# Attention weights turned on VectorE and normalized on GpSimd, in a fused attention and feed-forward kernel

## The chip, the cores and the metric

The kernel runs on the 8 cores of one Trainium2 chip. Each core takes 4096 of the 32768 tokens and shares nothing with the others. The time is that of the slowest core, in microseconds (us) of the device. It is 1660.09 us, the median of 3 runs (1657.82 to 1884.25).

## The reference, cut to what matters

```python
q = x @ Wq + bq                        # x: layer-normed input, D = 1024
kv = (x @ Wdown + bdown) @ Wup + bup   # latent width 256
q, k, v -> (token, 16 heads, 64)
# (the original also turns q and k of each token by the same rotary angle)
att = einsum('bthd,btgd->bthg', q, k) / 8      # per token: 16 heads against 16 heads
att = softmax(att, axis=-1)
out = einsum('bthg,btgd->bthd', att, v) @ Wout + bout
x = x + layernorm(out)
h = silu(ln(x) @ wg.T) * (ln(x) @ wu.T)        # 1024 -> 3072, int weights / 127
x = x + layernorm(h @ wd.T)
```

The attention is not over tokens: within one token, each of the 16 heads attends to the 16 heads of that same token. So the weights of a token are a 16 x 16 matrix. The rotary turn is the same for the q and the k of one token, so it falls out of their product, and the kernel leaves it out.

## The kernel before, in words

A core works through 8 tiles of 512 tokens (`NT`), first all of the attention and then all of the feed-forward part. The feed-forward weights need the memory of the attention, so the two stages do not overlap but for a few matmuls at the border.

**The attention stage.** A tile has 64 groups of 8 tokens. The 8 x 16 = 128 (token, head) pairs of a group are the 128 partitions, so the scores of a group are one 128 x 128 matmul with a mask that leaves only the pairs of the same token (8 extra rows of the contraction, 72 rows in all). Four groups are a quad: 512 columns, one bank of PSUM. A tile has 16 quads (`NQ`), and the loop runs in 16 slots a tile (`SLOTS`), one quad a slot. Two quads are an octet (`NO` = 8 a tile). The order on each engine is written out by hand: every engine runs the same loop over n = 16 T + s, does its share of the quad at hand, and calls `dense(T, s, part, ...)` (L208) twice, which names the projections of this slot: queries, keys, values and latent of tile T+1, output projection (`wout`) of tile T. An engine executes its instructions strictly in this order.

The path of a quad before the change: TensorE makes the scores (`scores`, L653) into one of 2 banks; VectorE takes the negated maximum of each row (`rowmax`, L1020); ScalarE takes the exponential into the bf16 buffer `P` (`exps`, L864, four activations of 128 x 128); TensorE transposes the 8 groups of an octet into PSUM (`turn`, L674); VectorE copies them to `PT` (`turned`, L1028); TensorE multiplies with the values (`attend`, L684): two matmuls of 64 columns a group, each with its own 128 x 128 weights out of `vz`, in which the values stand beside blocks of zeros; two more matmuls with ones give the sums Z, already spread over the partitions (L703, L704); ScalarE turns Z into 1/Z by a logarithm and an exponential (`over_z`, L876, L883 and L885); VectorE multiplies the outputs by it (`output`, L1036, L1046) into `aoT`, which `wout` (L637) reads. TensorE's `wout` waits for that multiply by the semaphore `v_o`.

**PSUM.** 8 banks: 2 for scores, one each for the transposes (`B_T`), the outputs (`B_O`) and Z (`B_Z`), and 3 as a ring for all projections (`RING`, L39, `free_ring`, L561): a projection waits until the engine that reads the bank's last content is through.

**Values.** They are made token by token (`vtm`), written to HBM (`v_d`) and read back with head and token on the partitions (`turn_v`, L300). The way back is 16 DMAs a half tile, one a head (L317), all issued from SyncE's queue, on which the loads of x stand too. Of a tile's values, parts 0 to 3 are made one tile ahead, parts 4 to 7 in the tile's own slots 0 and 1.

**Layer norms.** VectorE makes the statistics (`stats`, L946), GpSimd the inverse root by three small operations (`root`, L458), ScalarE or GpSimd applies them. After `wout`, ScalarE copies to `xm` (two buffers, L862); GpSimd's `add_x1` (L479) makes the root, applies it (L485), adds x (L489) and issues the store (L491). GpSimd also issues the seven casts of the feed-forward weights (`cast`, L470). Its order in a tile is root of the input norm, `add_x1`, and so on by turns.

**The feed-forward stage** (L761 to L795, L931 on, L1113 on) is 576 matmuls of 512 columns a tile.

The prediction speaks of these lines too: L616 (queries on TensorE) with its readers L843 (ScalarE, heads of one half) and L998 (VectorE, heads of the other half); the keys' readers L834 and L989; L807, the input norm on ScalarE; L681, the transposes of the weights; L695 and L697, the two matmuls of a group in `attend`; L647, the first matmul of an output projection, with the bias as 33 rows.

## Time and profile before

| what | us |
| --- | --- |
| median of 3 runs | 1660.09 |
| profiled execution, time | 1663.65 |
| its span on the slowest core (core 5) | 1662.1 |
| spans of the 8 cores | 1637.7 to 1662.1 |
| TensorE busy | 1525.2 (92%) |
| VectorE busy | 696.4 (42%) |
| ScalarE busy | 586.2 (35%) |
| GpSimd busy | 281.6 (17%) |

The page gives one execution on one core. "Busy" counts the time in which at least one instruction of the engine is under way; TensorE's matmuls overlap, so for its real load one reads the pitch, the start of one matmul to the start of the next. The shares are means over two stages of very different kinds; a stage is read by a view that cuts the span into stretches. A view of waits lists for each instruction what ended the idle time ahead of it. "PEclk" is the granted clock of TensorE as a share of 2.4 GHz.

### The profile page before, as it was taken

How to read it: one execution, taken by the hardware profiler on the slowest of the kernel's cores; microseconds unless marked ns; L12 is line 12 of the kernel's file. 1: busy time of each engine (PE TensorE's matmuls, PEld its weight loads, DVE VectorE, ACT ScalarE, POOL GpSimd, SP SyncE). 2: the span in 40 equal slices, each digit the busy share in tenths (PEclk: the TensorE clock that was granted, in tenths of full speed). 3: DMA queues.
4: the chain of work that ended last, by engine and by line, in shares of the span. 5: the costliest groups of instructions: out<-in, count | busy, mean ns of one | idle time of the engine just before them, and what ended most of it. 6: DMA issues, size and time to landing. Idle time of an engine off the chain costs nothing.

```text
span 1662.1 us, 25959 instructions; the slowest of 8 cores (1637.7 to 1662.1 us)
## 1 busy us (share of the span) xinstructions
PE 1525.2 (92%) x8800; PEld 731.0 (44%) x8800; DVE 696.4 (42%) x1096; ACT 586.2 (35%) x1178; POOL 281.6 (17%) x507
## 2 busy tenths in 40 slices
PE   3678898898888868999999999999999999999997
PEld 1244454444444434444444444444444444444443
DVE  5566677777677644223223223223223223323112
ACT  3465676777666753211211211211211211211111
POOL 1113434434334334001001001000000001001001
PEclk9798999999999989999999999999999999999999
DMA  8775657677685778502102102102102102101001
GB/s 248 125 117 157 135 170 155 162 158 148 176 159 155 141 230 294 214 26 89 38 15 101 39 14 102 38 13 102 39 14 89 41 24 78 49 1 66 36 1 64
DMA packets 114477, 167.20 MB, mean 101 GB/s; under 512 B 72045, under 2 KB 73069, under 8 KB 113646
## 3 DMA queue, kind: packets, MB, share of 16 engines
q1 hardware_dynamic: 107694, 127.79, 24.4%
q0 software_dynamic: 6656, 37.75, 12.3%
q8 instruction: 75, 1.23, 0.3%
q14 instruction: 52, 0.43, 0.1%
HBM read 144.55 MB, written 60.82 MB: 124 GB/s over the span
## 4 chain that ended last, share of the span: by engine, by line
PE 74%; DMA 6%; DVE 6%; SPq 4%; issue 4%; POOL 3%; ACT 2%; DVEq 0%; POOLq 0%; ACTq 0%
PE ps L769 20%; PE ps L749 20%; PE ps L783 20%; SPq L317 4%; PE ps L649 3%; PE ps L616 3%; DMA v_d<-arena 2%; DMA arena<-x 2%; DVE stat L948 1%; DMA arena<-wq_r 1%; DVE stat L949 1%; PE ps L632 1%; PE ps L592 1%; POOL arena L489 1%; DVE arena L998 1%
## 5 line engine op out<-in xcount | busy, mean ns | idle before, releaser
L769 PE MATMUL ps<-arena 128*128 128x512 bf16 x1536 | 362.8, 379 | 2.0 <-DVE arena L980 2.0
L783 PE MATMUL ps<-arena 128*128 128x512 bf16 x1536 | 362.8, 379 | 0.0
L749 PE MATMUL ps<-arena 128*128 128x512 bf16 x1536 | 335.1, 379 | 0.0
L1118 DVE SCALAR_TENSOR_TENSOR arena<-ps,arena 128x512 bf16<-128x512 f32 x192 | 132.7, 691 | 449.3 <-PE ps L783 449.0
L935 ACT ACTIVATE arena<-ps 128x512 bf16<-128x512 f32 x192 | 114.4, 597 | 473.1 <-PE ps L769 473.1
L463 POOL TENSOR_SCALAR stat<-stat 128x1 f32<-128x1 f32 x128 | 29.0, 227 | 1238.0 <-DVE stat L952 1235.5
L769 PEld LDWEIGHTS ps<-arena 128*128 128x128 bf16 x1536 | 150.2, 98 | 183.2 <-issue 2.2
L783 PEld LDWEIGHTS ps<-arena 128*128 128x128 bf16 x1536 | 150.3, 98 | 181.2
L749 PEld LDWEIGHTS ps<-arena 128*128 128x128 bf16 x1536 | 149.7, 98 | 177.9
L872 ACT ACTIVATE arena<-ps,ngmax 128x128 bf16<-128x128 f32 x512 | 145.5, 370 | 67.3 <-DVE ngmax L1025 67.3
L925 ACT ACTIVATE arena<-arena,stat 128x1024 f32<-128x1024 f32 x32 | 36.8, 1149 | 352.7 <-POOL stat L467 352.7
L616 PE MATMUL ps<-arena 128*128 128x512 bf16 x512 | 131.4, 405 | 28.8 <-ACT arena L834 19.8
L649 PE MATMUL ps<-arena 128*128 128x512 bf16 x512 | 127.7, 395 | 0.0
L1025 DVE TENSOR_REDUCE ngmax<-ps 128x4 f32<-128x512 f32 x128 | 87.8, 686 | 41.7 <-PE ps L669 39.5
L948 DVE BATCH_NORM_STATS2 stat<-ps 128x6 f32<-128x512 f32 x32 | 22.4, 699 | 181.6 <-PE ps L749 181.6
L616 PEld LDWEIGHTS ps<-arena 128*128 128x128 bf16 x512 | 50.0, 102 | 87.2 <-issue 44.0
L948 DVE BATCH_NORM_STATS2 stat<-arena 128x6 f32<-128x512 f32 x96 | 66.2, 689 | 43.1 <-DMA arena<-x 35.1
L489 POOL TENSOR_TENSOR arena<-arena 128x1024 f32<-128x1024 f32 x32 | 75.2, 2350 | 43.9 <-DMA arena<-x 38.2
L1101 DVE SCALAR_TENSOR_TENSOR arena<-ps,stat,arena 128x1024 f32<-128x1024 f32 x32 | 41.1, 1284 | 94.5 <-ACT arena L925 94.5
L465 POOL TENSOR_TENSOR stat<-stat,mhalf 128x1 f32<-128x1 f32 x128 | 72.9, 569 | 19.0
L649 PEld LDWEIGHTS ps<-arena 128*128 128x128 bf16 x512 | 46.2, 100 | 64.6 <-issue 22.3
L998 DVE TENSOR_SCALAR arena<-ps,c_bqs 64x512 bf16<-64x512 f32 x64 | 48.1, 755 | 56.6 <-PE ps L616 55.6
(68 smaller groups left out, 1389.7 us busy)
## 6 DMA issues: line engine op xcount, KB each, us to landing
arena<-x SPq DMA_DIRECT2D x64, 512.0 KB, 5.9
arena<-x_d SPq DMA_DIRECT2D x64, 512.0 KB, 4.3
x_d<-arena POOLq DMA_DIRECT2D x32, 512.0 KB, 4.7
y<-arena SPq DMA_DIRECT2D x32, 512.0 KB, 2.6
v_d<-arena SPq DMA_DIRECT2D x16, 512.0 KB, 6.5
arena<-v_d SPq DMA_DIRECT2D x256, 32.0 KB
arena<-wg_b SPq DMA_DIRECT2D x3, 2048.0 KB, 16.9
arena<-wu_b SPq DMA_DIRECT2D x3, 2048.0 KB, 17.9
```

Source lines behind the costliest of these rows:

```text
L465: e.tensor_tensor(s4[:, 14:15], s4[:, 13:14], mhalf, ALU.pow).then_inc(g_pow, 1)
L489: e.tensor_tensor(xr[:, n % 3, :], xr[:, n % 3, :], xm[:, n % 2, :], ALU.add).then_inc(g_x1, 1)
L616: mm = e.matmul(ps[:, b, :], wq[:, k, c * 128:(c + 1) * 128], xT[:, k, :], start=(k == 0), stop=(k == 7))
L649: mm = e.matmul(ps[:, b, :], aoT[:, c, s * 128:(s + 1) * 128], wo[:, c, half * 512:(half + 1) * 512], start=False, stop=(c == 7))
L749: mm = e.matmul(ps[:, b, :], hb[:, k, s * 128:(s + 1) * 128], wd[:, k, half * 512:(half + 1) * 512], start=(k == 0), stop=(k == 23))
L769: mm = e.matmul(ps[:, m % 2, :], wg[:, m // 8, k, m % 8 * 128:(m % 8 + 1) * 128], xT2[:, k, :], start=(k == 0), stop=(k == 7))
L783: mm = e.matmul(ps[:, 2 + m % 2, :], wu[:, m // 8, k, m % 8 * 128:(m % 8 + 1) * 128], xT2[:, k, :], start=(k == 0), stop=(k == 7))
L872: ex = e.activation(P[:, n % 4, g, :], ps[:, B_S + n % 2, g * 128:(g + 1) * 128], AF.Exp, bias=ngmax[:, j:j + 1])
L935: e.activation(hb[:, m, :], ps[:, m % 2, :], AF.Silu, scale=QSCALE).then_inc(a_silu, 1)
L948: e.bn_stats(s4[:, 0:6], first)
L1025: e.tensor_reduce(ngmax[:, 4 * i:4 * i + 4], ps[:, B_S + n % 2, :].rearrange("p (g e) -> p g e", g=4), AX.X, ALU.max, negate=True).then_in ...
L1118: e.scalar_tensor_tensor(hb[:, m, :], ps[:, 2 + m % 2, :], QSCALE, hb[:, m, :], ALU.mult, ALU.mult).then_inc(v_h, 1)
```

## The change

The weights of a token stay inside 16 x 16 blocks. The change orders the 128 partitions of a group as token x head (head fastest) instead of pair of heads x token, so a 32 x 32 block holds two whole tokens, and everything outside the diagonal blocks is zero. VectorE's transpose, which turns each 32 x 32 block by itself, then turns the whole matrix.

The exponentials now write float32 and also give the row sums (`accum_out`). VectorE takes the reciprocal. GpSimd multiplies each group of the quad by it (four `tensor_scalar` a quad, `weights`) into a bf16 buffer `Pn`. VectorE turns `Pn` into `PT`, SBUF to SBUF. `attend` runs quad by quad, at slot n for quad n-3 (scores of quad n+1 are made in the same slot, so four slots behind them): two matmuls a group, both with the same 128 x 64 weights, one for the even heads into partitions 0 to 63, one for the odd heads into 64 to 127; their moving operand takes every second column of `PT`. The matmuls for Z, the transposes on TensorE and the two activations of `over_z` are gone. ScalarE, in place of VectorE's multiply, copies the outputs to `aoT`, at the start of odd slots. The banks of T and Z go to the ring (4 banks) and the outputs (2 banks).

The norm after the output projection is applied by ScalarE (`normw`), GpSimd keeps its root and the addition; GpSimd's order becomes one `weights` a slot, and after it a root of the input norm in slot 0 of four, `add_x1` in slot 1, a root of the output norm in slot 2. The values come back by one DMA a half tile, 128 partitions, and parts 4 to 7 are made in slot 15 of the tile ahead. The order of the projections over the slots is a new one. Queries and keys are written with a step of 16 elements (32 bytes) in place of runs of 8 elements. Near the border to the feed-forward stage the last quads and output projections go between the first matmuls of that stage.

```diff
-RING = ("xp2", "xp3", "v4", "v5", "v6", "v7", "lat0", "lat1", "wo6", "wo7", "k0", "q0", ...
+RING = ("none", "wo4", "xp2", "xp3", "wo5", "lat0", "q0", "lat1", "q1", "wo6", "k0", "wo7", ...
+RING_BANKS = 4
...
-        B_S, B_T, B_O, B_Z, B_RING = 0, 2, 3, 4, 5
+        B_S, B_RING, B_O = 0, 2, 6
...
+        def head(ap, h):
+            return ap.rearrange("p (n h) -> p n h", h=H)[:, :, h]
...
-                for g in range(H):
-                    p0 = (g % 2) * 64 + (g // 2) * 8
...
-                    e.dma_start(dst, src).then_inc(s_vz, 16)
+                src = v_d.rearrange("(j t) (g d) -> (t g) j d", t=8, g=H)[:, 32 * half:32 * (half + 1), :]
+                e.dma_start(vz[:, 32 * half:32 * (half + 1), :], src).then_inc(s_vz, 16)
...
+            def weights(n):
+                i = n % NQ
+                e.wait_ge(v_rz, n + 1)
+                if n >= 4:
+                    e.wait_ge(v_pt, n - 3)
+                for g in range(4):
+                    j = 4 * i + g
+                    ts = e.tensor_scalar(Pn[:, n % 4, g * 128:(g + 1) * 128], P[:, n % 4, g, :], rz[:, j:j + 1],
+                                         None, ALU.mult)
+                ts.then_inc(g_pn, 1)
...
             def add_x1(t, s):
-                root(LNW, s, v_varw, n + 1, g_nbw)
-                e.wait_ge(g_nbw, n + 1)
-                e.wait_ge(a_wo, 2 * n + 2)
-                e.tensor_scalar(xm[:, n % 2, :], xm[:, n % 2, :], s4[:, 14:15], s4[:, 15:16], ALU.mult,
-                                ALU.add).then_inc(g_wn, 1)
-                e.wait_ge(g_wn, n + 1)
+                e.wait_ge(a_wn, n + 1)
                 e.wait_ge(s_xr[n % 3], 16 * (n // 3 + 1))
...
+            for n in range(SLOTS * TILES):
+                T, s = divmod(n, SLOTS)
+                weights(n)
+                if s % 4 == 0:
+                    ln1(T + 2, s // 4)
+                elif s % 4 == 1:
+                    add_x1(*divmod(4 * T + s // 4 - 3, 4))
+                elif s % 4 == 2:
+                    rootw(*divmod(4 * T + s // 4 - 2, 4))
+                if s == 3 and T < NCAST:
                     cast(T)
...
-            def turn(n):
...
             def attend(n):
...
+                if n >= 4 and i % 2 == 0:
+                    e.wait_ge(a_o, n // 2 - 1)
                 e.wait_ge(v_pt, n + 1)
-                for g in range(8):
-                    j = 8 * o + g
-                    e.matmul(ps[:, B_O, g * 64:(g + 1) * 64], vz[:, 64 + 128 * j:192 + 128 * j],
-                             PT[:, n % 2, g, 0, :], start=True, stop=False)
-                    mm = e.matmul(ps[:, B_O, g * 64:(g + 1) * 64], vz[:, 128 * j:128 * j + 128],
-                                  PT[:, n % 2, g, 1, :], start=False, stop=True)
+                turned = PT[:, n % 4, :].rearrange("p (g e r) -> p g e r", g=4, r=2)
+                for g in range(4):
+                    col = (i % 2) * 256 + g * 64
+                    for r in range(2):
+                        mm = e.matmul(ps[64 * r:64 * r + 64, B_O + n // 2 % 2, col:col + 64], vz[:, 4 * i + g, :],
+                                      turned[:, g, :, r], start=True, stop=True)
                 mm.then_inc(p_av, 1)
-                e.matmul(ps[:, B_Z, :], c_ones[:, 64:192], PT[:, n % 2, :, 0, :], start=True, stop=False)
-                e.matmul(ps[:, B_Z, :], c_ones[:, 0:128], PT[:, n % 2, :, 1, :], start=False,
-                         stop=True).then_inc(p_z, 1)
...
-                if s % 2 == 1:
-                    turn((n - 1) // 2)
-                else:
-                    attend(n // 2 - 1)
+                attend(n - 3)
...
             def exps(n):
                 if n >= 4:
-                    e.wait_ge(p_T, (n - 4) // 2 + 1)
+                    e.wait_ge(g_pn, n - 3)
...
-                                      bias=ngmax[:, j:j + 1])
+                                      bias=ngmax[:, j:j + 1], accum_out=zsum[:, j:j + 1])
...
+            def output(n):
+                e.wait_ge(p_av, 2 * n + 2)
...
+                e.copy(aoT[:, :, o * 64:(o + 1) * 64], ps[:, B_O + n % 2, :].rearrange("p (n c) -> p c n", c=8)).then_inc(a_o, 1)
+            def normw(t, s):
+                e.wait_ge(g_nbw, n + 1)
+                e.activation(xm[:, n % 2, :], xm[:, n % 2, :], AF.Identity, scale=st4[:, 14:15],
+                             bias=st4[:, 15:16]).then_inc(a_wn, 1)
...
-                e.tensor_scalar(heads(qp[t % 2][0:64, :, 1, :], c), by_group(ps[64:128, ring_bank("q", c, t), :]),
+                e.tensor_scalar(head(qp[t % 2][0:64, :], 2 * c + 1), ps[64:128, ring_bank("q", c, t), :],
...
+            def over_z(n):
+                e.wait_ge(a_exp, n + 1)
+                e.reciprocal(rz[:, 4 * i:4 * i + 4], zsum[:, 4 * i:4 * i + 4]).then_inc(v_rz, 1)
+            def turned(n):
+                e.wait_ge(g_pn, n + 1)
+                if n >= 4:
+                    e.wait_ge(p_av, n - 3)
+                e.transpose(PT[:, n % 4, :], Pn[:, n % 4, :]).then_inc(v_pt, 1)
...
                 rowmax(n + 1)
...
                 dense(T, s, 0, xp, no_part, keys, queries, values, no_part)
-                if s % 2 == 1:
-                    turned((n - 1) // 2)
+                turned(n - 1)
+                over_z(n)
```

## Rows read from the trace of the kernel before

**Rows 1.** Stretches: length; busy PE, PEld, DVE, ACT, POOL; clock; DMA share; GB/s.

```profile
82.00:163.40 81.40, 63.66 (x507) 33.50 (x506) 50.69 (x81) 48.89 (x118) 16.53 (x28) 0.90 0.62 139
163.40:583.00 419.60, 368.12 (x2924) 193.62 (x2922) 296.06 (x477) 289.30 (x685) 160.30 (x234) 0.98 0.69 155
583.00:655.00 72.00, 54.60 (x420) 28.10 (x418) 30.68 (x53) 33.34 (x87) 28.36 (x35) 0.88 0.84 286
655.00:1662.10 1007.10, 998.04 (x4791) 459.08 (x4788) 275.93 (x430) 180.68 (x250) 66.11 (x182) 1.00 0.15 54
```

**Rows 2.** Timeline of TensorE, 236 to 243 us: start, length, line, count.

```profile
236.90 0.19 PE L695 MATMUL ps<-arena 128*128 128x64 bf16 x1
...
237.37 0.38 PE L703 MATMUL ps<-arena,c_ones 128*128 128x512 bf16 x1
...
237.89 0.39 PE L647 MATMUL ps<-arena,c_two 33*128 33x512 bf16 x1
238.21 1.90 PE L649 MATMUL ps<-arena 128*128 128x512 bf16 x8
239.95 0.39 PE L669 MATMUL ps<-arena 72*128 72x128 bf16 x4
...
242.33 0.61 PE L681 MATMUL ps<-c_ident,arena 128*128 128x128 bf16 x8
242.77 0.59 PE L605 MATMUL ps<-arena 128*128 128x512 bf16 x2
```

**Rows 3.** Waits, 0 to 660 us: who waited for whom, total us, times, longest.

```profile
POOL arena L489 <- DMA arena<-x: 38.2, 6, 12.2
...
PE ps L616 <- ACT arena L834: 19.8, 7, 3.1
PE ps L647 <- DVE arena L1046: 19.7, 16, 1.4
...
PE ps L695 <- DMA arena<-v_d: 14.4, 2, 9.0
```

**Rows 4.** Timeline of GpSimd, 233 to 240 us: a root and `add_x1`.

```profile
233.03 0.23 POOL L463 TENSOR_SCALAR stat<-stat 128x1 f32<-128x1 f32 x1 [7.22 <-DVE stat L952]
...
234.14 0.26 POOL L467 TENSOR_SCALAR stat<-stat 128x1 f32<-128x1 f32 x1 [0.17 <-POOL stat L465]
234.64 1.19 POOL L485 TENSOR_SCALAR arena<-arena,stat 128x1024 f32<-128x1024 f32 x1 [0.24 <-POOL stat L467]
236.04 2.35 POOL L489 TENSOR_TENSOR arena<-arena 128x1024 f32<-128x1024 f32 x1 [0.21 <-POOL arena L485]
238.93 0.65 POOL L491 DMA_DIRECT2D x_d<-arena  x1 [0.54 <-POOL arena L489]
```

**Rows 5.** Timeline of ScalarE, 237 to 239 us.

```profile
237.75 1.14 ACT L872 ACTIVATE arena<-ps,ngmax 128x128 bf16<-128x128 f32 x4
238.75 0.62 ACT L883 ACTIVATE arena<-ps 128x512 f32<-128x512 f32 x1
```

**Rows 6.** Groups by line, whole span: count, busy us, mean ns, idle before, releaser.

```profile
L949 DVE BATCH_NORM_STATS2 stat<-arena 128x6 f32<-128x512 f32 x96 | 64.9, 676 | 0.0
...
L989 DVE TENSOR_SCALAR arena<-ps,c_bias 64x512 bf16<-64x512 f32 x64 | 47.3, 754 | 10.3 <-PE ps L605 9.1
...
L1046 DVE TENSOR_TENSOR arena<-ps,arena 128x512 bf16<-128x512 f32 x64 | 43.9, 686 | 42.3 <-ACT arena L885 36.2 <-PE ps L649 6.1
...
L925 ACT ACTIVATE arena<-arena,stat 128x1024 f32<-128x1024 f32 x32 | 36.8, 1149 | 352.7 <-POOL stat L467 352.7
L862 ACT COPY arena<-ps 128x512 f32<-128x512 f32 x64 | 36.5, 580 | 57.2 <-PE ps L649 57.2
...
L952 DVE BATCH_NORM_AGGREGATE stat<-stat 128x2 f32<-128x12 f32 x128 | 26.7, 209 | 13.6 <-DVE stat L949 0.5
...
L888 ACT ACTIVATE c_bqs<-c_bias 128x8 f32<-128x8 f32 x1 | 0.2, 211 | 0.0
```

**Rows 7.** Timeline of SyncE's queue, 40 to 135 us.

```profile
90.51 33.84 SPq L317 DMA_DIRECT2D arena<-v_d  x16
```

More of the change, by code:

```diff
@@ L231, in dense @@
                     xp(1, 1)
+                    for i in range(4, 8):
+                        values(0, i)
             elif part == 0:
+                if s in (0, 1):
+                    wout(T - 1, s + 4)
+                elif s in (2, 3):
+                    lat(T + 1, s - 2)
+                elif s in (4, 5):
+                    wout(T - 1, s + 2)
+                elif s in (6, 7):
+                    queries(T + 1, s - 4)
+                elif s in (8, 9):
+                    wout(T, s - 8)
+                elif s in (10, 11):
+                    queries(T + 1, s - 6)
+                elif s in (12, 13):
+                    wout(T, s - 10)
+                elif s == 14:
+                    queries(T + 1, 7)
+                else:
+                    values(T + 1, 4)
+                    values(T + 1, 5)
+            else:
                 if s == 0:
@@ L708, in pe_program @@
+                mm.then_inc(p_av, 1)
+            e.wait_ge(s_const, 48)
             xp(0, 0)
@@ L751, in down @@
                 mm.then_inc(p_dn, 1)
-            wout(TILES - 1, 5)
-            turn(NO * TILES - 1)
+            attend(NQ * TILES - 4)
+            wout(TILES - 1, 4)
+            attend(NQ * TILES - 3)
             xp2(0, 0)
             xp2(0, 1)
-            attend(NO * TILES - 1)
+            wout(TILES - 1, 5)
+            attend(NQ * TILES - 2)
             xp2(0, 2)
@@ L772, in pe_program @@
                     if u == 0 and m == 0:
+                        attend(NQ * TILES - 1)
+                        e.wait_ge(a_wo, 8 * TILES - 2)
+                    elif u == 0 and m == 1:
                         wout(TILES - 1, 6)
                         wout(TILES - 1, 7)
+                        e.wait_ge(a_wo, 8 * TILES - 1)
                     if u == 0 and m % 8 == 0:
@@ L899, in act_program @@
             e.copy(wv, wv_f).then_inc(a_wv, 1)
-            for n in range(-SLOTS, SLOTS * TILES + 1):
+            for n in range(-SLOTS, SLOTS * TILES):
                 T, s = divmod(n, SLOTS)
@@ L926, in less_mean @@
                              bias=stat[:, LN3, s, 15:16]).then_inc(a_yb, 1)
-            wout(TILES - 1, 6)
-            wout(TILES - 1, 7)
-            e.wait_ge(p_z, NO * TILES)
+            wout(TILES - 1, 4)
+            output(NO * TILES - 2)
+            wout(TILES - 1, 5)
             for u in range(TILES):
@@ L935, in act_program @@
                     e.activation(hb[:, m, :], ps[:, m % 2, :], AF.Silu, scale=QSCALE).then_inc(a_silu, 1)
+                    if u == 0 and m == 0:
+                        output(NO * TILES - 1)
+                    elif u == 0 and m == 1:
+                        wout(TILES - 1, 6)
+                        wout(TILES - 1, 7)
+                    elif u == 0 and m in (2, 3):
+                        normw(TILES - 1, m)
                     if more and m % 5 == 4:
@@ L1063, in dve_program @@
                     e.tensor_tensor(bo[32:33, :], rows, bo[0:1, :], ALU.subtract).then_inc(v_bo, 1)
-                if T == -1 and s == 1:
-                    e.memset(vz, 0.0).then_inc(v_zero, 1)
                 if T == -1 and s in (4, 7):
@@ L1103, in result @@
                                        ALU.add).then_inc(v_y, 1)
-            xp2(0, 0)
-            xp2(0, 1)
+            turned(NQ * TILES - 1)
+            for s in range(SUB):
+                xp2(0, s)
             projected(TILES - 1, 2)
-            xp2(0, 2)
-            xp2(0, 3)
-            output(NO * TILES - 1)
-            projected(TILES - 1, 3)
             for u in range(TILES):
@@ L1119, in dve_program @@
                                            ALU.mult).then_inc(v_h, 1)
+                    if u == 0 and m == 1:
+                        projected(TILES - 1, 3)
                     if more and m % 5 == 2 and m < 20:
```

247 lines of the change are left out of this document (90 added, 157 removed), and 2 rows, old and new, of the table _off.

## The prediction

> **What bounds the kernel now.** I read the stretches first. Behind 655 us lies the feed-forward stage, 1007 us with TensorE busy for 998 of them at a granted clock of 1.00 [rows 1]; the change touches only its first matmuls. The attention stage is what can move: tile 0 takes 81.4 us, tiles 1 to 6 take 419.6 / 6 = 69.9 us each, tile 7 takes 72.0 us with the DMA engines 84% busy [rows 1]. In tiles 1 to 6 a tile holds 49.3 us of VectorE, 48.2 of ScalarE, 26.7 of GpSimd [rows 1].
>
> For TensorE the busy time misleads, so I read the pitch. Eight 512-column matmuls take 239.95 - 238.21 = 1.74 us, 0.2175 each; eight of 128 columns 242.77 - 242.33 = 0.44, 0.055 each; the 16 of 64 columns in `attend` 237.37 - 236.90 = 0.47, 0.029 each; the bias matmul with its 33 rows 0.32, which is 0.10 more than its columns need [rows 2]. A tile has 188 matmuls of 512 columns in its projections, 12 of them with the bias, and 32 transposes of x: 188 x 0.2175 + 12 x 0.10 + 32 x 0.055 = 43.9 us. Scores add 64 x 0.055 = 3.5, transposes of the weights 3.5, `attend` 8 x 0.47 = 3.8, Z 16 x 0.2175 = 3.5. Sum 58.2 of 69.9 us. TensorE is the fullest engine, and 11.7 us a tile are waits in an order that every engine keeps. Two of them are named in the waits: `wout` waits for the multiply by 1/Z, 19.7 us in 16 times, and the queries wait for ScalarE, 19.8 us in 7 times [rows 3]. The second begins on GpSimd, where the root of the input norm stands behind `add_x1` and the casts; the norm is late, and the keys' copy behind it.
>
> **TensorE.** Gone are Z (3.5) and the transposes (3.5). `attend` keeps 128 matmuls of 64 columns a tile, but writes to half the partitions at a time. The trace has no such matmul. Lower bound: 0.029 each, no more than now. Upper bound: 0.10 each, the bias matmul's surplus, paid every time [rows 2]. I take 0.029 for each and the surplus of 0.10 twice a quad, when the array goes into the narrow form and back: 16 x (8 x 0.029 + 0.20) = 6.9 us. That is the nearer row, since the bias matmul is also one that leaves part of the array out. TensorE then has 43.9 + 3.5 + 6.9 = 54.3 us a tile, 3.9 less.
>
> **The two waits.** `output` now runs at slot 2k+5 for octet k, so for `wout` in slots 8 and 9 it is over in slot 7; the 19.7 us go. The root of the input norm stands only behind one quad's `weights`; the 19.8 us go. Over 8 tiles each is 2.5 us a tile. What TensorE alone would allow is 69.9 - 3.9 - 5.0 = 61.0 us.
>
> **GpSimd** is what is late next, because it now stands in every quad's path. Its `tensor_scalar` of 128 elements lies between L467, one element, 0.26 us, and L485, 1024 elements, 1.19 us [rows 4]: 0.26 + 127 x 0.93 / 1023 = 0.38. Bounds: 0.26, no cost per element, and 0.55, if the change from float32 to bf16 makes an element as dear as L489's second input does: 0.26 + 127 x 2.35 / 1024 [rows 4]. A quad is 4 x 0.38 + 0.3 for two waits = 1.8 us. A root takes 234.14 + 0.26 - 233.03 = 1.37 us; `add_x1` without root and L485 takes 238.93 + 0.65 - 236.04 = 3.5 [rows 4], 3.8 with its new wait. Four slots: 4 x 1.8 + 2 x 1.37 + 3.8 = 13.7, with the casts 14.1: 56 us a tile. So it is not the bound as a sum, but as a sequence it nearly is: in slot 1 `add_x1` stands between quad 1 and quad 2, and VectorE wants quad 2 some 0.7 us ahead of the reciprocal two slots on. These two slots can't be shorter than 3.8 + 2 x 1.8 + 0.7 = 8.1 us. The other two go at TensorE's 61.0 / 8 = 7.6. A tile: 4 x (8.1 + 7.6) = 62.8 us.
>
> **ScalarE.** Off: two activations of 0.62 an octet [rows 5], 9.9 us a tile. On: 8 copies of outputs at 0.58, 4.6; 4 norms at 1.15, 4.6 [rows 6]; and the row sums. No row shows an accumulator; bounds are 0 and 0.21, a whole small activation (L888 [rows 6]), for each of 64 exponentials, beside a pitch of 1.00 / 4 = 0.25 now [rows 5]. I take 0.10: 6.4. ScalarE goes from 48.2 to 53.9 us (47.5 to 61). Hidden under TensorE while that holds; the waits grow.
>
> **VectorE.** Off: 8 copies of the turned weights and 8 multiplies, 16 of L1046's length, 11.0 us. On: 16 transposes of 128 x 512, which I take at L949's 0.68 (same elements, SBUF to SBUF), 10.8, and 16 reciprocals at most at L952's 0.21, 3.3 [rows 6]. 49.3 becomes 52.4. Its `turned` waits for GpSimd, and behind it in the queue stand the statistics and the ring's readers.
>
> For the three engines that are fuller and wait for each other I add 2.7 us to the 62.8, a quarter of the 11.7 us of waits now: **65.5 us a tile**, 4.4 less, 35 us in 8 tiles.
>
> **Values and SyncE.** In tile 0 issuing L317 took 33.8 us [rows 7], and `attend` waited 9.0 us for it; the other such wait is 14.4 - 9.0 = 5.4 us, in tile 7 [rows 3]. Parts 4 to 7 are now made before the tile begins and needed a slot later, and 15 of 16 issues are gone from the queue on which x stands: 14.4 us go. Bounds 0 and all that tile 0 is longer, 81.4 - 69.9 = 11.5, plus 5.4. The one DMA moves the same pieces of 128 bytes; what its issue costs doesn't matter below 10 us, as the next issues of x have slack. What stands against it: `add_x1` waited 38.2 us for x [rows 3], and such a wait now holds the quads. It comes three to four slots later than before, so I take none of it.
>
> **Start and border.** Four parts of the values, 10 matmuls at 0.2175 = 2.2 us, move from tile 0 into the start; the fourth bank and the missing memset of `vz` work against that. I take 0 (-2 to +2). Behind the last scores, a quad has to go through maximum, exponential, reciprocal, GpSimd and transpose, 0.7 + 1.4 + 0.3 + 1.8 + 0.7 = 4.9 us, with 7 us of transposes, `wout` and gate matmuls beside it: +2 us (0 to 5).
>
> **Sum.** 1663.65 - 35 - 14.4 + 2 = 1616 against the profiled execution, which is 3.6 us above the median: I expect **1613 us**.
>
> **The rivals.** Their totals are against the profiled execution, as the sum.
>
> **Narrow matmuls are dear** (chance 0.17). At 0.10 each, TensorE has 43.9 + 3.5 + 16 x (0.8 + 0.2) = 63.4 us a tile, 5.2 more than now. With the two waits gone and my 2.7 added, the tile is 72.8 us, the total 1674; at 0.065, half-way, 68.3 and 1638. For it: no row shows weights of 64 columns changed at the pitch of 0.029. Against it: so many matmuls of any other shape keep to their columns. The Trainium skill (TensorEngine Tiling (Array Packing), Restrictions) says that column tiling disables the fast weight load. By TensorE: Matmul & The Clock Gate, LDWEIGHTS, of the same skill, 64 columns would then take 53 ns, an estimate with which `attend` would be 16 x (0.43 + 0.2) = 10.1 us, the tile 66.9, the total 1627.
>
> **Writes with a step are dear** (0.16); this is the one on the other side. Queries and keys go to SBUF one element every 32 bytes. Runs of 8 elements cost hardly anything: L989 takes 0.75 us where L1046, in runs too, takes 0.69 [rows 6]. An element costs (0.68 - 0.21) / 500 = 0.93 ns on VectorE (L949, L952 [rows 6]). At half rate each of 16 copies a tile there takes 0.48 us more, and as much on ScalarE: 60.1 and 61.6 us, all of it in front of ring banks that TensorE waits for. The tile is 65.5 + 7.7 = 73.2, the total 1663.65 + 26 - 12.4 = 1677; with an accumulator at 0.21 as well, ScalarE has 68.6, the tile some 76, the total 1700. It ends behind the kernel before once a stepped write costs more than 0.37 us extra. The Trainium skill (SBUF — State Buffer, the note on SBUF cachelines) says that each access that crosses to a new 16-byte line pays a penalty; by it every element of these copies pays, and the result would be on this side.
>
> **GpSimd is slow** (0.10): at 0.55 a quad is 2.5 us, four slots 4 x 2.5 + 2.7 + 3.8 = 16.5, the tile 4 x (3.8 + 5.0 + 0.7 + 7.6) + 2.7 = 71.1, the total 1661.
>
> **Less is late** than I think (0.12): the tile is TensorE's 61, the total 1580. **New waits eat it** (0.08): the tile stays at 69.9 and only the DMA's part is gained, 1651.
>
> **How the numbers follow.** My forecast has 0.37, from 1595 to 1635, and is the likeliest: 1613. A difference under 2% can hardly be told from none here, so faster is below 1627, slower above 1693. Faster: four fifths of 0.37, all of 0.12 and a fifth of the narrow rival's 0.17, 0.45. Slower: half of the step rival's 0.16 and 0.05 for terms at their upper ends together, 0.13. The rest is 0.42. The range leaves out about a tenth at each end, the better half of "less is late" below and a part of the step rival above: 1583 to 1692.
>
> **What would show it.** Tiles of 65.5 us and a pitch of 0.44 us for `attend` with its changes of form; `tensor_scalar` on GpSimd at 0.38; the copies of queries and keys at 0.75 and 0.68 as now; `wout` without its wait; no wait for `v_d` in tiles 0 and 7. I am wrong if VectorE's transpose waits for GpSimd in each slot, or if it takes over 1 us by itself.

## The result, and the profile after

The kernel after takes 1801.7 to 1802.8 us in its undisturbed executions, against 1657.8 to 1660.1 before: a ratio of 1.0866, 95% interval 1.0842 to 1.0891. It is slower by 8.7%, and the forecast of 1613 us and its range up to 1692 are wrong. (Both kernels also have slower executions, in which some cores show a lower granted clock; they are left out of this, of every ratio and, for e14_runs_spread, of the time given.) The profiled execution took 1802.75 us, with a span of 1801.2.

The stretches of the kernel after, read as [rows 1] (length; busy PE, PEld, DVE, ACT, POOL; clock; DMA share; GB/s):

```profile
184.60:623.90 439.30, 337.82 (x2062) 139.19 (x2060) 387.46 (x481) 390.75 (x871) 297.30 (x496) 0.82 0.60 127
...
778.00:1801.00 1023.00, 1010.56 (x4851) 464.16 (x4850) 278.64 (x435) 187.24 (x258) 70.00 (x187) 1.00 0.16 56
```

The first row holds five tiles: 87.9 us each, where [rows 1] had 69.9 and the forecast 65.5. In one tile VectorE is busy for 77.5 us (49.3 before) and ScalarE for 78.2 (48.2 before). Both are nearly full, and TensorE, with less to do, waits; its mean granted clock is 0.82 of 2.4 GHz, against 0.98. The last row starts a little earlier in the work than its counterpart and holds 60 matmuls more; otherwise the feed-forward stage is what it was.

The groups by line, as [rows 6], show what filled the two engines:

```profile
L863 ACT ACTIVATE arena<-ps,ngmax 128x128 f32<-128x128 f32 x512 | 190.0, 405 | 40.0 <-DVE ngmax L1033 40.0
...
L834 ACT ACTIVATE arena<-ps,c_bqs 64x512 bf16<-64x512 f32 x64 | 160.2, 2533 | 0.7 <-PE ps L622 0.7
L1006 DVE TENSOR_SCALAR arena<-ps,c_bqs 64x512 bf16<-64x512 f32 x64 | 154.4, 2435 | 10.8 <-PE ps L622 9.2
L997 DVE TENSOR_SCALAR arena<-ps,c_bias 64x512 bf16<-64x512 f32 x64 | 150.4, 2458 | 7.5 <-PE ps L611 6.0
...
L483 POOL TENSOR_SCALAR arena<-arena,rz 128x128 bf16<-128x128 f32 x512 | 300.9, 602 | 176.7 <-DVE rz L1041 174.6
...
L1051 DVE STREAM_TRANSPOSE arena<-arena 128x512 bf16<-128x512 bf16 x128 | 90.9, 710 | 70.9 <-POOL arena L483 61.2
```

L834, L1006 and L997 are copies of queries and keys (L825 is the fourth, 2.53 us). They took 0.75 us on VectorE before [rows 6] and take 2.44 now; ScalarE's went from 0.68 to 2.53. This is ScalarE's row for the queries in the kernel before:

```profile
L843 ACT ACTIVATE arena<-ps,c_bqs 64x512 bf16<-64x512 f32 x64 | 43.3, 678 | 32.9 <-PE ps L616 32.8
```

The elements and the input are the same; only the place of each output element changed, from runs of 8 to one element every 32 bytes. Also read the row of L483: a GpSimd operation takes 0.60 us, beyond the forecast's upper bound of 0.55.

The waits, 0 to 800 us, as [rows 3]:

```profile
DVE arena L1051 <- POOL arena L483: 61.2, 37, 3.6
...
PE ps L675 <- ACT arena L834: 46.9, 8, 9.4
PE ps L622 <- ACT arena L825: 44.3, 20, 3.2
...
PE ps L653 <- ACT arena L875: 19.9, 9, 2.6
```

TensorE waits for ScalarE's copies, and VectorE for GpSimd. The last row is the output projection, which waits for ScalarE's copy of the outputs (`output`, L875). One such place on TensorE's timeline:

```profile
406.80 0.38 PE L675 MATMUL ps<-arena 72*128 72x128 bf16 x4 [0.87 <-ACT arena L863]
410.35 3.57 PE L622 MATMUL ps<-arena 128*128 128x512 bf16 x8 [3.16 <-ACT arena L825]
```

```profile
410.40:413.90 3.50, 3.50 (x10) 0.98 (x12) 3.44 (x6) 3.50 (x11) 2.39 (x5) 0.50 0.36 150
```

TensorE stood for 3.16 us, and the eight matmuls behind that took 3.57 us, where eight took 1.90 in [rows 2]: the stretch of these matmuls (second fence, columns as in the first) has a granted clock of 0.50, the lower of the two levels, 1.2 GHz. In the 2 us from 406 the granted clock was still 1.00; it fell while TensorE stood. A wait here costs more than its own length. ScalarE's timeline beside it:

```profile
407.67 2.43 ACT L825 ACTIVATE arena<-ps,c_bias 64x512 bf16<-64x512 f32 x1
409.59 2.70 ACT L834 ACTIVATE arena<-ps,c_bqs 64x512 bf16<-64x512 f32 x1
411.75 0.64 ACT L863 ACTIVATE arena<-ps,ngmax 128x128 f32<-128x128 f32 x1
...
412.29 0.41 ACT L863 ACTIVATE arena<-ps,ngmax 128x128 f32<-128x128 f32 x1
```

The first exponential behind the copies has a record of 0.64 us, the second one of 0.41. The first begins at 411.75, 0.54 us before the copy's record ends at 409.59 + 2.70 = 412.29, so part of it is the tail of the copy.

### The profile page after: what moved, and what is told of

The parts are those of the page before. It is cut to its first block, busy times and chain, and to the rows that moved or that the text cites. A ratio compares the mean times of both kernels' runs of the same rounds, so it can differ in the third digit from the quotient of the medians.

```text
span 1801.2 us, 25671 instructions; the slowest of 8 cores (1791.0 to 1801.2 us)
## 1 busy us (share of the span) xinstructions
PE 1563.6 (87%) x8160; PEld 692.5 (38%) x8160; DVE 909.8 (51%) x1223; ACT 826.1 (46%) x1658; POOL 543.6 (30%) x987
## 4 chain that ended last, share of the span: by engine, by line
PE 70%; DVE 10%; issue 8%; ACT 5%; POOL 3%; DMA 2%; SPq 1%; DVEq 0%; POOLq 0%; ACTq 0%
PE ps L737 18%; PE ps L759 17%; PE ps L774 17%; PE ps L622 5%; PE ps L655 4%; DVE arena L997 3%; PE ps L638 2%; DVE arena L1006 2%; POOL arena L483 2%; PE ps L598 1%; ACT arena L863 1%; ACT arena L825 1%; DVE arena L1051 1%; ACT arena L834 1%; PE ps L675 1%
## 5 line engine op out<-in xcount | busy, mean ns | idle before, releaser
L483 POOL TENSOR_SCALAR arena<-arena,rz 128x128 bf16<-128x128 f32 x512 | 300.9, 602 | 176.7 <-DVE rz L1041 174.6
L774 PEld LDWEIGHTS ps<-arena 128*128 128x128 bf16 x1536 | 150.1, 98 | 184.6 <-issue 3.8
L759 PEld LDWEIGHTS ps<-arena 128*128 128x128 bf16 x1536 | 150.5, 98 | 183.5 <-issue 3.4
L737 PEld LDWEIGHTS ps<-arena 128*128 128x128 bf16 x1536 | 149.7, 98 | 177.9
L863 ACT ACTIVATE arena<-ps,ngmax 128x128 f32<-128x128 f32 x512 | 190.0, 405 | 40.0 <-DVE ngmax L1033 40.0
L622 PE MATMUL ps<-arena 128*128 128x512 bf16 x512 | 144.4, 435 | 49.0 <-ACT arena L825 44.3
L834 ACT ACTIVATE arena<-ps,c_bqs 64x512 bf16<-64x512 f32 x64 | 160.2, 2533 | 0.7 <-PE ps L622 0.7
L1006 DVE TENSOR_SCALAR arena<-ps,c_bqs 64x512 bf16<-64x512 f32 x64 | 154.4, 2435 | 10.8 <-PE ps L622 9.2
L997 DVE TENSOR_SCALAR arena<-ps,c_bias 64x512 bf16<-64x512 f32 x64 | 150.4, 2458 | 7.5 <-PE ps L611 6.0
L825 ACT ACTIVATE arena<-ps,c_bias 64x512 bf16<-64x512 f32 x64 | 151.7, 2530 | 1.1 <-PE ps L611 1.1
L675 PE MATMUL ps<-arena 72*128 72x128 bf16 x512 | 56.0, 238 | 82.2 <-ACT arena L834 46.9
L1051 DVE STREAM_TRANSPOSE arena<-arena 128x512 bf16<-128x512 bf16 x128 | 90.9, 710 | 70.9 <-POOL arena L483 61.2
L863 ACT ACTIVATION_READ_ACCUMULATOR arena<-ps,ngmax 128x1 f32 x512 | 115.3, 226 | 0.0
```

The lines of the kernel that those rows point to most:

```text
L483: ts = e.tensor_scalar(Pn[:, n % 4, g * 128:(g + 1) * 128], P[:, n % 4, g, :], rz[:, j:j + 1], None, ALU.mult)
L622: mm = e.matmul(ps[:, b, :], wq[:, k, c * 128:(c + 1) * 128], xT[:, k, :], start=(k == 0), stop=(k == 7))
L737: mm = e.matmul(ps[:, b, :], hb[:, k, s * 128:(s + 1) * 128], wd[:, k, half * 512:(half + 1) * 512], start=(k == 0), stop=(k == 23))
L759: mm = e.matmul(ps[:, m % 2, :], wg[:, m // 8, k, m % 8 * 128:(m % 8 + 1) * 128], xT2[:, k, :], start=(k == 0), stop=(k == 7))
L774: mm = e.matmul(ps[:, 2 + m % 2, :], wu[:, m // 8, k, m % 8 * 128:(m % 8 + 1) * 128], xT2[:, k, :], start=(k == 0), stop=(k == 7))
L825: e.activation(head(kk[t % 2][0:64, :], 2 * c), ps[0:64, ring_bank("k", c, t), :], AF.Identity, bias=c_bias[0:64, 10 + c:11 + c]).then_inc ...
```

## The experiments

### Are the stepped writes the cause?

Two kernels test it from both sides: the kernel after without the steps, and the kernel before with nothing but the steps.

```diff
 def head(ap, h):                                   # e1_runs
-    return ap.rearrange("p (n h) -> p n h", h=H)[:, :, h]
+    return ap[:, h * NT:(h + 1) * NT]
```

> The changed kernel, but queries and keys are written in one run of 512 elements per head in place of a step of 32 bytes; the scores then pair the wrong elements, all amounts of work stay. Theory A (stepped writes): the 32 copies of queries and keys a tile fall from 2.43 to 2.53 us back to 0.68 to 0.76, the tile from 87.9 to 66 to 72 us, the time to 1630 to 1670. Theory B (GpSimd at 0.60 us an operation in each quad's path, with ScalarE's added work): little goes, 1740 to 1800, and VectorE's transposes wait more for GpSimd than before.

Measured: 1.0047 times the kernel before (1.0019 to 1.0075), 1666 us. The copies are back at 0.755 and 0.68 us, and 136 of the 144 us lost are gone:

```profile
L997 DVE TENSOR_SCALAR arena<-ps,c_bias 64x512 bf16<-64x512 f32 x64 | 46.7, 755 | 7.9 <-remote 5.5 <-PE ps L611 1.0
...
L834 ACT ACTIVATE arena<-ps,c_bqs 64x512 bf16<-64x512 f32 x64 | 43.8, 688 | 4.8 <-PE ps L622 4.7
```

```diff
-    return ap[:, :, c * 8:(c + 1) * 8]             # e2_before_step: runs of 8 elements
+    return ap[:, :, c]                             # on "p (n h) -> p n h", each head a step of 16
```

> The kernel before, with the stepped writes of queries and keys alone (scores pair the wrong elements). Theory A: each copy goes from 0.68 or 0.76 to about 2.5 us, 14 us more a tile on VectorE and 15 on ScalarE; VectorE has 76 and ScalarE 78 us a tile, so the tile is 80 to 90 us and the time 1740 to 1810. Theory B: the old order hides it as the engines have 20 us of room in a tile, under 1700.

Measured: 1.0903 (1.0881 to 1.0926), 1810 us, the upper edge of what was expected. The step alone, in a kernel with none of the other edits, costs more than the whole change does. What the rest of the change brings is therefore small beside it.

Which engine's copies set the tile? In e8_step_scalar VectorE's eight heads are written contiguously and ScalarE's eight with a step of 16 bytes:

```diff
+    if h % 2 == 1:
+        return ap[:, 4096 + h // 2 * NT:4096 + (h // 2 + 1) * NT]
+    return ap[:, 0:4096].rearrange("p (n h) -> p n h", h=8)[:, :, h // 2]
```

> The kernel after with only ScalarE's eight heads written with a step (of 16 bytes) and VectorE's eight contiguous; the scores then pair elements of the wrong tokens, their count and shapes are unchanged. VectorE's load of a tile falls from 77.5 us by 16 times 1.68 to 50.6, ScalarE's stays at 78.2. Theory A (each engine's load bounds the tile, since TensorE waits for both halves of a bank): most of the loss stays, a tile of 80 to 87 us, 1740 to 1795. Theory B (VectorE's copies are what binds): ScalarE's are hidden, 1665 to 1700. Theory C (the loss is the sum of both engines' extra): halfway, 1725 to 1740.

Measured: 1.0756 (1.0732 to 1.078), 1784 us. ScalarE's steps alone bring back 118 of the 136 us, so VectorE's add only 18 on top of them. The halfway time of Theory C and VectorE as the only bound (Theory B) fall. What VectorE's steps cost by themselves was not run; they may cost as much alone, as TensorE waits for both halves of a bank.

### What does the price go by?

In e3_steps heads 0 and 1 are written with step 1, heads 2 and 3 with step 2, 4 to 7 with step 4, 8 to 15 with step 8 (`k = 1 if h < 2 else 2 if h < 4 else 4 if h < 8 else 8`).

> The changed kernel with heads 0 and 1 written with a step of 1 element, 2 and 3 with 2, 4 to 7 with 4, 8 to 15 with 8 elements (16 bytes). If the cost is one per line of 16 bytes, steps of 1, 2 and 4 cost 0.76, about 0.76 and 1.2 to 1.5 us on VectorE, and the step of 8 the same 2.4 us as the step of 16. If it grows with the distance alone, the step of 8 costs about half of the step of 16's surplus, 1.6 us.

VectorE's timeline of e3_steps; the keys' copies (L998) stand in the order of their heads, here steps 1, then 2 and 4 (one row of two), 4, and 8:

```profile
347.87 0.76 DVE L998 TENSOR_SCALAR arena<-ps,c_bias 64x512 bf16<-64x512 f32 x1
350.28 2.06 DVE L998 TENSOR_SCALAR arena<-ps,c_bias 64x512 bf16<-64x512 f32 x2
...
355.31 1.36 DVE L998 TENSOR_SCALAR arena<-ps,c_bias 64x512 bf16<-64x512 f32 x1
...
369.07 2.50 DVE L998 TENSOR_SCALAR arena<-ps,c_bias 64x512 bf16<-64x512 f32 x1
```

The two copies of the second row overlap. A stretch that ends before the second begins shows the first alone:

```profile
350.28 0.80 DVE L998 TENSOR_SCALAR arena<-ps,c_bias 64x512 bf16<-64x512 f32 x1
```

0.76 at step 1; 0.80 at step 2; 1.36 at step 4 (8 bytes); 2.50 at step 8 (16 bytes); and 2.43 at step 16 in the kernel after. So the price stops growing when each element has 16 bytes for itself: what counts is how many 16-byte lines a copy begins, 64, 128, 256, 512 and 512. From 256 lines to 512 it grows by (2.50 - 1.36) / 256 = 4.45 ns a line; with 64 or 128 lines that hides, all but 0.04 us, under the 0.76 us of the elements. These are lengths of records, and two that follow each other overlap: a copy behind another one of step 8 starts 2.12 us after it. ScalarE's rows are nearly the same (0.69, 1.39, 2.54). The run was executed once; its copies agree from tile to tile.

The Trainium skill (SBUF — State Buffer, the note on SBUF cachelines) says that at least two hits in a 16-byte line are needed for full bandwidth, and that each access that crosses to a new line pays a penalty. The trace agrees on the line and on the penalty. But at step 4 each line has two elements, and the copy takes 1.36 us, not 0.76: two hits do not suffice for bf16 written by these engines.

### What binds behind it: GpSimd

With the steps gone, the timeline of GpSimd in e1_runs has hardly a gap:

```profile
402.00 2.34 POOL L483 TENSOR_SCALAR arena<-arena,rz 128x128 bf16<-128x128 f32 x4
404.43 0.23 POOL L459 TENSOR_SCALAR stat<-stat 128x1 f32<-128x1 f32 x1
404.80 0.57 POOL L461 TENSOR_TENSOR stat<-stat,mhalf 128x1 f32<-128x1 f32 x1
405.55 0.26 POOL L463 TENSOR_SCALAR stat<-stat 128x1 f32<-128x1 f32 x1 [0.18 <-POOL stat L461]
405.78 2.36 POOL L483 TENSOR_SCALAR arena<-arena,rz 128x128 bf16<-128x128 f32 x4
```

and VectorE waits for it (DVE L1051 <- POOL L483: 116.2 us in 82 times). One operation for the quad takes the place of four:

```diff
-for g in range(4): e.tensor_scalar(Pn[.. g ..], P[.. g ..], rz[:, j:j + 1], None, ALU.mult)
+e.tensor_tensor(Pn[quad n], P[quad n], rz[:, 4*i:4*i+4].unsqueeze(2).to_broadcast([128, 4, 128]), ALU.mult)
```

> e1_runs with the four GpSimd operations of a quad replaced by one tensor_tensor of 512 elements with the reciprocals broadcast. From the 2.35 us for 1024 elements of two inputs: about 1.2 to 1.3 us a quad in place of 2.34. If GpSimd's hand-off binds once the writes are cheap, the time falls by 20 to 60 us against e1_runs; if TensorE or ScalarE binds, by less than 10.

Measured: 0.9892 (0.9863 to 0.9922), 1644 us, 22 less than e1_runs. A quad takes 1.04 us of GpSimd instead of 2.34, and the 116.2 us of waits fall to 10.4. The same edit on the kernel after, steps kept:

> The kernel after, its copies with a step kept, and GpSimd's four operations a quad made one of 512 elements. Nothing is left out. Theory A (the copies bind both VectorE, 77.5 of 87.9 us a tile, and ScalarE, 78.2; GpSimd is under their cover): most of the 22 us that the one operation brought with contiguous copies is absent, 1790 to 1803. Theory B (the hand-off through GpSimd is a latency that adds to the copies): the 22 us come here too, 1775 to 1785.

Measured: 1.0693 (1.0669 to 1.0717), 1774 us, 28 less than the kernel after. My Theory A fell: full as they are, VectorE and ScalarE did not cover GpSimd. VectorE's 61.2 us of waits for GpSimd fall to 8.8. That they counted because they stood in front of its own late copies is argued, not shown.

### A layout whose writes and reads are both cheap

The score matmul wants, in one group, 16 heads next to each other for every token. It can have that with runs, if several groups are interleaved: the runs then go over groups. With blocks of eight groups (e5_blocks_of_8) a copy writes runs of 8 elements, and a matmul reads 8 elements apart:

```diff
+return ap.rearrange("p (b t h j) -> p b t h j", t=8, h=H, j=8)[:, :, :, h, :]      # head: writes
+return ap.rearrange("p (b e j) -> p b j e", e=128, j=8)[:, j // 8, j % 8, :]       # group: score operands
```

> The kernel after with one GpSimd operation a quad, and with queries and keys laid out in blocks of eight groups (token, head, group): a copy then writes runs of 8 elements (16 bytes), reads PSUM 8 elements apart, and the score matmuls read both operands 8 elements apart. Nothing is left out. Theory A (only the number of 16-byte lines that a copy begins matters, and reads with a step are free on all engines): the copies keep 0.76 us on VectorE and 0.70 on ScalarE, the score matmuls keep their pitch of 0.055 us, the time is that of the contiguous kernel with one GpSimd operation, 1640 to 1650. Theory B (the step costs where it is read): if reads of PSUM with a step cost as the writes did, the copies stay at 2.4 us and the time is above 1770; if only TensorE's reads cost, twice 0.055 us for 64 matmuls and as much for 64 weight loads adds 3.5 to 7 us to a tile, 1670 to 1700, with rows of the scores at 0.11 us.

Measured: 0.9996 (0.9978 to 1.0014), 1659 us, 15 more than e4_runs_one_op; neither theory named that time. The copies are at 0.755 and 0.68 us, though they now read PSUM 32 bytes apart, so reads of PSUM with this step cost VectorE and ScalarE nothing. TensorE pays instead. Its timelines, of e5_blocks_of_8, then e10_step_weights (only the stationary operand with a step), then e9_blocks_of_4:

```profile
409.83 1.13 PE L679 MATMUL ps<-arena 72*128 72x128 bf16 x4
410.78 1.48 PE L626 MATMUL ps<-arena 128*128 128x512 bf16 x6
```

```profile
306.87 0.40 PE L679 MATMUL ps<-arena 72*128 72x128 bf16 x4
307.11 1.25 PE L602 MATMUL ps<-arena 128*128 128x512 bf16 x5
```

```profile
308.78 0.64 PE L679 MATMUL ps<-arena 72*128 72x128 bf16 x4
309.24 1.05 PE L602 MATMUL ps<-arena 128*128 128x512 bf16 x4
```

Four score matmuls take 0.95 us from start to next start in the first, 0.24 in the second, 0.46 in the third. With contiguous operands one starts 0.055 us after the other, in the kernel before and after, which is 0.22 for four.

> The kernel with blocks of eight groups, but the score matmuls read their moving operand, the keys, contiguously and only the stationary one, the queries, 8 elements apart; each score then pairs a query with the wrong keys, counts and shapes are unchanged. Theory A (the moving operand's step makes the pitch of 0.255 us, the weight load with a step, 0.145 us against 0.097, lies beside the matmul before it): the pitch falls to 0.055 to 0.10 us. Theory B (the stationary operand's step makes it): it stays at 0.25.

It is the moving operand: 0.238 us for 128 columns at 16 bytes, four times the contiguous pitch and not the twice of Theory B of e5_blocks_of_8, and 0.06 when only the weights have the step (one execution, 1647 us).

> The kernel with queries and keys in blocks, the blocks of four groups instead of eight: a copy writes 128 runs of 4 elements (8 bytes), each beginning a line of its own, and the score matmuls read 4 elements (8 bytes) apart. Nothing is left out. With blocks of eight a score matmul of 128 columns took 0.255 us from one to the next (four in 1.02), against 0.055 with contiguous operands. Theory A (the price of a write goes by the lines that a copy begins, 4.45 ns each: 128 of them are 0.57 us, still under the 0.75 that the elements take; TensorE's reads too go by lines, and at 8 bytes two columns share one): the copies take 0.75 to 0.82 us, a score matmul 0.12 to 0.14 us, 5 to 8 us off each tile's TensorE load, 1630 to 1650. Theory B (any step costs TensorE the same): still 0.255 us and about 1655. Theory C (short runs cost the writes by the run): the copies take over 1 us.

Measured: 0.9929 (0.9906 to 0.9951), 1649 us. At 8 bytes, two columns to a 16-byte line, the pitch is 0.115, half; the copies, now of 128 lines, still take 0.755 us. A price by lines fits TensorE's reads too, 0.95 / 512 = 1.9 ns a line. A price by distance would fit them as well, since no run reads more than 16 bytes apart.

### The rest of the gap: x comes late

e4_runs_one_op has cheap copies and a cheap hand-off and still stands 31 us above the forecast. Its VectorE waits 63.3 us in 9 times for x, where the kernel before waited 35.1 us in 9 times. I first took the order in SyncE's queue for the cause and moved one load ahead (`load_xin(T + 3, 0)` before `load_xr(T, 2)`):

> The same, and SyncE issues the first x load of the tile after next ahead of the residual load that waits for a store of x1, instead of behind it. Nothing is left out. Theory A (the 63 us for which VectorE waits for x in the contiguous kernel with one GpSimd operation come from the place in the queue: the load was issued at 314.8 us, 10 us after its buffer was free at 305): most of it goes, 15 to 45 us faster than without, 1600 to 1630. Theory B (the load is late because the transfers themselves are slow while the weights are cast, or VectorE's wait only moves to the next work that is late): under 6 us faster.

> The contiguous kernel with one GpSimd operation a quad, and the first x load of the tile after next issued ahead of the residual load that waits for a store of x1 (queries and keys lie in runs by head, so the scores pair the wrong tokens). With blocks of eight groups this order changed nothing (0.9993 against 0.9996), but there TensorE had 12.8 us more to do in a tile. Theory A (here, where VectorE waits 63 us for x in nine places, the place in the queue decides): 1610 to 1632. Theory B (the wait is for the transfers, which share the DMA engines with the weights' cast, or it hides another wait just behind): 1636 to 1648, as without.

> Blocks of four groups with the order of the loads changed in the same way. Nothing is left out. Theory A (the reads and writes are then both nearly as short as with contiguous operands): as the contiguous kernel with this order, within 10 us of it. Theory B (the pitch of 0.255 us stays): within 5 us of the kernel with blocks of eight, 1650 to 1662.

Measured: 0.9993 (0.9965 to 1.0021), 0.9896 (0.9869 to 0.9923) and 0.9902 (0.9865 to 0.994), against 0.9996, 0.9892 and 0.9929 without. The order does nothing that can be told; that theory fell. The trace of e12_four_x_first points to another cause. First the timelines of GpSimd and of SyncE's queue, each in its own fence, then two stretches (columns as above), then VectorE's wait:

```profile
157.22 0.61 POOL L480 DMA_DIRECT2D wg_b<-wg_r  x1
157.84 0.50 POOL L480 DMA_DIRECT2D wu_b<-wu_r  x1
158.33 0.50 POOL L480 DMA_DIRECT2D wd_b<-wd_r  x1
```

```profile
157.98 8.00 SPq L307 DMA_DIRECT2D arena<-x  x2
```

```profile
155.00:185.00 30.00, 24.13 (x164) 11.65 (x164) 17.85 (x33) 21.26 (x69) 13.69 (x20) 0.95 0.89 125
185.00:195.00 10.00, 2.58 (x8) 0.75 (x9) 5.25 (x10) 2.34 (x9) 2.47 (x5) 0.50 0.57 211
```

```profile
189.46 0.69 DVE L961 BATCH_NORM_STATS2 stat<-arena 128x6 f32<-128x512 f32 x1 [14.28 <-DMA arena<-x]
```

At 157 us GpSimd issues the three transfers that turn a seventh of the feed-forward weights to bf16, and SyncE two loads of x. For the 30 us from 155 the DMA engines are 89% busy, and VectorE gets its x at 189.46, over 31 us after the first of the two loads was issued; the median load of x in this run lands after 6.7 us. TensorE runs dry, and its granted clock is 0.50, the 1.2 GHz level, in the stretch behind. The next kernels issue the three transfers apart, and keep the x load ahead:

```diff
-if s == 3 and T < NCAST:
-    cast(T)
+if s in (3, 8, 13) and T < NCAST:
+    cast(T, s // 5)          # one of the three
```

> The kernel with blocks of four groups and the x loads first, and the three transfers that turn a seventh of the feed-forward weights to bf16 in DRAM issued at slots 3, 8 and 13 of a tile instead of all at slot 3. Nothing is left out. Theory A (x comes late because the three transfers, 24 to 29 us to land, hold the DMA engines at 0.88 to 0.95 while two x loads go out beside them): the 48.8 us for which VectorE waits for x falls to under 20, 15 to 35 us faster, 1610 to 1632. Theory B (it is their sum that counts, and x is then late a little in three places): VectorE's wait for x stays above 40 us and the time within 6 us of 1645.

> The contiguous kernel (each head's queries and keys in one run, so that the scores pair the wrong tokens) with one GpSimd operation, the x loads first and the three transfers spread in the same way. It has all that the forecast of 1613 supposed, copies at 0.75 and 0.69 us, a short hand-off, and x in time. Theory A (what the forecast missed beside the copies is the wait for x): 1605 to 1625. Theory B (something else holds a tile above the forecast's 65.5 us): above 1632.

> The kernel before with the three transfers of the weights issued behind the first ln1, the first add_x1 and the second add_x1 of a tile instead of together. Nothing is left out. Its VectorE waits for x about 20 us in three places (13.6, 1.6, 4.5). Theory A (the same collision, smaller): 3 to 15 us faster, 1645 to 1657. Theory B (its tile is set by the two waits on TensorE, which have room for a late x): within 3 us of before.

Measured: e13_four_spread 0.9689 (0.9646 to 0.9732), 1610 us; e14_runs_spread 0.9642 (0.9624 to 0.9659), some 1600 us, below its expected 1605; e15_before_spread 1.0092 (1.0056 to 1.0127), 1675 us. From the waits, 60 to 740 us, of e12_four_x_first and of e13_four_spread:

```profile
DVE stat L961 <- DMA arena<-x: 40.0, 6, 14.3
DVE stat L961 <- DMA arena<-x_d: 8.0, 2, 5.1
```

```profile
DVE stat L961 <- DMA arena<-x: 13.4, 3, 7.8
DVE stat L961 <- DMA arena<-x_d: 9.3, 2, 6.6
```

The waits of these two rows fall by 25.3 us in all, and the time by 36. The load of x that is issued beside the first transfer now lands after 15 us in place of 31. That the place of the transfers makes the kernel slow or fast is shown; where the rest of the 36 us comes from stays open. Five tiles of e14_runs_spread take 316.3 us, 63.3 each (a stretch, columns as above):

```profile
152.00:468.30 316.30, 284.07 (x2061) 129.72 (x2060) 255.06 (x480) 262.95 (x871) 192.93 (x256) 0.96 0.76 180
```

The kernel before does not gain; there the spreading makes it 0.9% slower, against both theories. Its waits, 60 to 740 us, and behind them VectorE's without the spreading; the other two are in [rows 3]:

```profile
POOL arena L489 <- DMA arena<-x: 60.3, 9, 13.7
DVE stat L952 <- DMA arena<-x: 43.1, 6, 9.6
PE ps L699 <- DMA arena<-v_d: 25.1, 7, 7.4
```

```profile
DVE stat L948 <- DMA arena<-x: 27.5, 5, 13.6
```

GpSimd's wait for x rose from 38.2 to 60.3 us, VectorE's from 27.5 to 43.1, TensorE's for the values from 14.4 to 25.1. That the later casts met transfers that had been free, and that this makes the 15 us, is argued, not shown.

**e13_four_spread is the best version that computes everything**: this change with blocks of four groups, one GpSimd operation a quad, the x load ahead and the casts spread, 3.1% faster than the kernel before.

## Why the prediction was wrong, point by point

- **The step that failed** is the one sentence that the copies of queries and keys stay "at 0.75 and 0.68 as now". They take 2.44 and 2.53 us: +1.69 on each of 16 copies a tile on VectorE, +1.85 on ScalarE. With the measured prices the prediction's own loads would have been 52.4 + 27.0 = 79.4 and 53.9 + 29.6 = 83.5 us, against 77.5 and 78.2 measured in a tile of 87.9, instead of 62.8 on the path. (The sums are a little above, as the records of copies that follow each other overlap.) The runs put 136 us on it (after against e1_runs).
- **The rival on the other side named the right mechanism** and its place, ring banks that TensorE waits for, and its point of turning (0.37 us a copy) was passed by far. Its price was mis-sized: half rate, 0.48 us, came from the cost of an element, when the cost is one of lines. Hence 1677 instead of 1802. Its other step, that all of the surplus stands in front of TensorE, was too strict: with 16 x 1.69 its tile would be 65.5 + 27.0 = 92.5 us, and 87.9 were measured. The Trainium skill (SBUF — State Buffer, the note on SBUF cachelines), quoted there, spoke against this change: each access that crosses to a new 16-byte line pays. The trace agrees, all 512 elements pay. I gave the case 0.16. The rows of before could not price it, and the range should have carried a far larger bound.
- **GpSimd** took 0.60 us where I took 0.38 (bounds 0.26 and 0.55). A quad is 2.34 us, not 1.8. My line between one element and 1024 went through an operation from float32 to float32; whether the bf16 output, the short length or the kind of operation makes the rest is not shown. What it cost: 22 us (e1_runs against e4_runs_one_op), and 28 with the steps kept. "VectorE's transpose waits for GpSimd in each slot" was a sign of being wrong; it waited 37 times in 128 quads here, and 82 times in e1_runs.
- **x and the casts.** I noted the 38.2 us in which `add_x1` waits for x and took none, as it "comes three to four slots later"; VectorE's 35.1 us of waits for x I did not name. In the kernel after VectorE waits for x 9.1 us only, in a tile of 87.9. Once a tile is short it waits again, 61.4 us in e11_runs_x_first, and spreading the casts is worth 44 us (against e14_runs_spread). That the casts' place counts I did not see.
- **TensorE: the forecast was near, a little too dear.** `attend` takes 0.25 us for the 8 matmuls of a quad, from the first to the start of what follows, and the change into its form shows ahead of them:

```profile
398.11 1.90 PE L655 MATMUL ps<-arena 128*128 128x512 bf16 x8
...
399.94 0.32 PE L694 MATMUL ps<-arena 128*64 128x64 bf16 x8
400.19 0.60 PE L611 MATMUL ps<-arena 128*128 128x512 bf16 x2
```

  The eight of 512 columns take 1.83 us up to `attend` where they need 1.74, so the way in costs 0.09. The eight narrow ones start within 0.12 us, and the next matmul starts 0.13 behind the last. With 0.25 + 0.09 = 0.34 us a quad the tile pays 5.4 us, where I took 6.9 and the narrow rival 16.

  The Trainium skill says that column tiling disables the fast weight load (TensorEngine Tiling (Array Packing), Restrictions), and its figure for loading weights (TensorE: Matmul & The Clock Gate, LDWEIGHTS) gives the estimate of 53 ns for 64 columns. Eight such loads would be 0.43 us, and the rows have 0.25 for all eight with their matmuls; the measurement decides.
- **ScalarE's accumulator**: the pitch of an exponential went from 0.25 to 0.34 us, +0.09; I took 0.10. **VectorE**: transposes 0.71 for 0.68, reciprocals 0.136, under the bound of 0.21.
- **The two waits** of [rows 3], 5.0 us a tile in my sum, are not gone in the kernel after. `wout` waits no longer for the multiply, but for ScalarE's copy that took its place (L653 on L875): 19.9 us in 9 times, where it was 19.7. With contiguous writes it is 5.0 (e1_runs). And the queries' wait for ScalarE, which I had counted as gone with GpSimd's late root, is 44.3 us instead of 19.8, now through the copy L825 itself.
- **Values**: no wait for `v_d` is left, as forecast, and the issue on SyncE takes 0.38 us instead of 33.8 [rows 7]. In the short tiles of e14_runs_spread one comes back, 9.7 us.
- **The forecast as a whole** comes near to e14_runs_spread: 63.3 us a tile for 65.5, some 1600 for 1613. In part that is luck. That kernel has no stepped writes and its casts are spread, which the forecast did not ask for; its quad takes 1.04 us of GpSimd and not the 1.8 of my sum; and its VectorE still waits 34.6 us for x, of which I took none.

## What to carry to other kernels

When an edit moves where elements land, count the 16-byte lines that one instruction begins per partition before and after. For 512 bf16 elements each line beyond some 128 cost 4.45 ns on VectorE or ScalarE here (1.9 ns a line for TensorE's moving operand); a layout with runs of 8 bytes on both sides came near to free on both. When a mechanism is known that no row of the trace can price, keep the range open to the far bound, not to the mildest one. And when the tile gets shorter, look at what transfers share the DMA engines in the same slots: beside three bulk transfers issued together, a load of x landed 31 us after its issue, where 6.7 is the median of that run.

## What the runs showed of the hardware that I had not expected

- The cost of a stepped write stops growing at 16 bytes: 0.80 us at a step of 4 bytes, 1.36 at a step of 8 bytes, 2.50 at 16, 2.43 at 32, for 64 partitions x 512 bf16.
- TensorE's moving operand pays for a step too (0.055, 0.115, 0.238 us for 128 columns at 2, 8, 16 bytes), while a stationary operand with a step of 16 bytes makes its weight load 0.145 us instead of 0.097, and the pitch hardly changes (0.06).
- On GpSimd four operations of 128 columns with a scalar per partition take 2.34 us, and one of 512 columns with the scalars broadcast 1.04.
- VectorE and ScalarE read PSUM 32 bytes apart at no cost: 0.755 and 0.68 us for 64 x 512 float32, as contiguous.
- Matmuls of 64 columns that write to half the partitions, with a weight load for each, start within 0.12 us for eight; the way into this form costs 0.09 us.
